# Eight expert shares sent through DRAM and broadcast back by DMA, with a third output bank and another split of the inner blocks

### Which function is being tuned?

```python
x = x + gnn(layernorm(x), x2, adj, adj, ...)       # two branches adj @ x, three layers each, merged
x = x + ffn(layernorm(x), ...)                     # only the half of the rows with the largest weights
x = x + weights(adj) @ (layernorm(x) @ W + B)
x = x + moe(layernorm(x), Wg, bg, W1, b1, W2, b2)

def moe(x, Wg, bg, W1, b1, W2, b2):                # E = 8 experts, K = 2, D = 128, H = 512
    scores = x @ Wg.T + bg
    top, idx = top_k(scores, 2)
    combine = sum(softmax(top)[..., None] * one_hot(idx, 8), axis=-2)
    for e in range(8):
        h = relu(x @ W1[e].T + b1[e])
        y = h @ W2[e].T + b2[e]
        out = out + combine[..., e:e + 1] * y
    return out
```

### Which lines change?

The eight share products, the matrix `pick` and its preparation are gone. The combined shares are transposed once in float32, copied to `cTs`, stored to DRAM (16 KB), and read back by four transfers that each spread two experts' rows over all partitions (512 KB each). Experts' outputs take three banks in turn (5, 0, 7) instead of two. Of the four inner blocks ScalarE evacuates two (2 and 3) instead of one, and VectorE two instead of three. The order of ScalarE's and VectorE's work around experts 2 and 3 changes with it.

```diff
@@ -212,11 +209,13 @@
         w1lo = sb("w1lo", [P, E, HB * P], f32r)
         zhi = sb("zhi", [P, CW], f32r)
         zlo = sb("zlo", [P, CW], f32r)
-        cTs = sb("cTs", [P, CW], f32r)
+        cTs = sb("cTs", [P, CW])
         w2hi = sb("w2hi", [P, E, HB, D], f32r)
         w2lo = sb("w2lo", [P, E, HB, D], f32r)
         cmp = ms[:, 1, 0:15 * T].rearrange("p (s t) -> p s t", s=15)
-        cbs = [ms[:, s, :] for s in range(2)]
+        SG = 2
+        shares = [hspare[:, q * SG * CW:(q + 1) * SG * CW] for q in range(E // SG - 1)] + [ms[:, :, :].rearrange("p b c -> p (b c)")]
+        cbs = [shares[e // SG][:, e % SG * CW:(e % SG + 1) * CW] for e in range(E)]
         gsum = hT[:, HB - 1, :]
         res = hT[:, 2, :].rearrange("p (t d) -> p t d", t=CT)
         yT = z[:, :, :].rearrange("p t d -> p (t d)")
@@ -236,8 +235,8 @@
 
             return HALF[1] if e < 2 else slice(0, CW)
 
-        def share_bank(e):
-            return bank[7 if e < E - 1 else 1]
+        def y_bank(e):
+            return bank[(5, 0, 7)[e % 3]]
 
         def W(name):
             a, b = cols[name]
...
@@ -402,6 +401,11 @@
                 load_weights(u)
             for q in range(E // EG):
                 load_parts(w2hi, w2lo, 1, q, w2_in)
+            sp.wait_ge(cT_ready, 1)
+            sp.dma_start(share_dram[:, :], cTs[0:E, :]).then_inc(share_stored, 16)
+            sp.wait_ge(share_stored, 16)
+            for q in range(E // SG):
+                sp.dma_start(shares[q], share_dram[q * SG:(q + 1) * SG, :].rearrange("e c -> (e c)").partition_broadcast(P)).then_inc(share_in[q], 16)
             sp.wait_ge(out_a_ready, 1)
             sp.dma_start(out_v[:, 0:HT, :], outt[:, 0:HT, :]).then_inc(stored, 16)
             sp.wait_ge(out_ready, 1)
...
@@ -543,19 +547,6 @@
             late_scale(LATE // CT, NC - 1)
             with_ffn(NC - 1)
             late_scale(NC - 1, NC)
-
-            def place_ones():
-
-                pool.memset(cTs[:, :].bitcast(f32), 0.0).then_inc(cT_cleared, 1)
-                pool.wait_ge(xa_used, T)
-                for half, buf in enumerate((outt, x3)):
-                    own.link(pool.memset(buf[:, :, :], 0.0))
-                    own.link(pool.affine_select(out=buf[:, :, :], in_=buf[:, :, :], compare_op=ALU.not_equal, fill=1.0,
-                                                base=-half * E // 2, pattern=[[-1, E // 2], [0, P]], channel_multiplier=1))
-                    pool.affine_select(out=buf[:, :, :], in_=buf[:, :, :], compare_op=ALU.not_equal, fill=1.0,
-                                       base=-E - half * E // 2, pattern=[[-1, E // 2], [0, P]], channel_multiplier=1).then_inc(ones_placed, 1)
-
-            place_ones()
 
             def first_low(e, k):
                 pool.wait_ge(hhi_a, e * HB + k + 1)
@@ -751,10 +742,6 @@
                     act.activation(VM[:, t, 0:D - 1], XU[:, t, 0:D - 1], ACT.Identity, bias=nmr[:, t:t + 1],
                                    scale=rsx[:, t:t + 1]).then_inc(z2_ready, 1)
 
-            for half, buf in enumerate((outt, x3)):
-                act.wait_ge(ones_placed, half + 1)
-                act.activation(pick[:, half * E // 2:(half + 1) * E // 2, :], buf[:, :, :], ACT.Copy).then_inc(pick_ready, 1)
-
             def sum_out(h):
                 act.wait_ge(sum_done, h + 1)
                 act.activation(gsum[:, HALF[h]], bank[(2, 0)[h]][:, HALF[h]], ACT.Copy).then_inc(g_evac, 1)
@@ -786,55 +773,48 @@
             first_half(1)
             experts_copy(1)
 
-            def hidden_high(e, blocks=range(KP)):
+            def hidden_high(e, blocks=range(HF)):
                 if e >= 2:
 
                     act.wait_ge(down2_done, e - 1)
                 h = own_half(e)
                 for k in blocks:
-                    act.wait_ge(hfull_ready, e * KP + k + 1)
+                    act.wait_ge(hfull_ready, e * HF + k + 1)
                     act.activation(hhi[e % 2][:, k, h], hfull[e % 2][:, k, h], ACT.Copy).then_inc(hhi_ready, 1)
 
-            def hidden_last(e):
+            def hidden_late(e, k):
                 h = own_half(e)
-                a = cols["moe_b1"][0] + HB * e + KP
-                act.wait_ge(up2_done, HB * (e + 1))
+                a, n = cols["moe_b1"][0] + HB * e + k, (HB - HF) * e + k - HF + 1
+                act.wait_ge(up2_done, HB * e + k + 1)
                 if e >= 2:
 
-                    act.wait_ge(hlo_last, e - 1)
+                    if k < KP:
+                        act.wait_ge(hlo_ready, KP * (e - 1))
+                    else:
+                        act.wait_ge(hlo_last, e - 1)
                     act.wait_ge(down2_done, e - 1)
-                act.activation(hfull[e % 2][:, KP, h], bank[1 + KP][:, h], ACT.Relu, bias=wp[:, a:a + 1]).then_inc(hfull_last, 1)
-                act.wait_ge(hfull_last, e + 1)
-                act.activation(hhi[e % 2][:, KP, h], hfull[e % 2][:, KP, h], ACT.Copy).then_inc(hhi_last, 1)
-
-            def share(e):
-                act.wait_ge(cb_done, e + 1)
-                if e >= 2:
-
-                    act.wait_ge(y_used, e - 1)
-                act.activation(cbs[e % 2], share_bank(e)[:, :], ACT.Copy).then_inc(cb_ready, 1)
+                act.activation(hfull[e % 2][:, k, h], bank[1 + k][:, h], ACT.Relu, bias=wp[:, a:a + 1]).then_inc(hfull_late, 1)
+                act.wait_ge(hfull_late, n)
+                act.activation(hhi[e % 2][:, k, h], hfull[e % 2][:, k, h], ACT.Copy).then_inc(hhi_ready if k < KP else hhi_last, 1)
 
             hidden_high(0)
-            hidden_last(0)
+            hidden_late(0, 2)
+            hidden_late(0, 3)
             act.preload_act_table_set("exp_and_others")
             act.wait_ge(diff_ready, 1)
             act.activation(pe2[:, :], pd[:, :], ACT.Exp).then_inc(exp_ready, 1)
             hidden_high(1)
-            hidden_last(1)
-            hidden_last(2)
-            hidden_high(2, range(0, 1))
+            hidden_late(1, 2)
+            hidden_late(1, 3)
+            hidden_high(2)
+            hidden_late(2, 2)
             act.wait_ge(cT_done, 1)
-            act.wait_ge(cT_cleared, 1)
-            act.activation(cTs[0:2 * E, :], bank[7][0:2 * E, :], ACT.Copy).then_inc(cT_ready, 1)
-            hidden_high(2, range(1, KP))
-            share(0)
-            for e in range(E):
-                if e:
-                    share(e)
-                if 0 < e < E - 2:
-                    hidden_high(e + 2)
-                if 0 < e < E - 2:
-                    hidden_last(e + 2)
+            act.activation(cTs[0:E, :], bank[7][0:E, :], ACT.Copy).then_inc(cT_ready, 1)
+            hidden_late(2, 3)
+            for e in range(3, E):
+                hidden_high(e)
+                hidden_late(e, 2)
+                hidden_late(e, 3)
 
         @block.vector
         def _(dve):
@@ -1242,7 +1222,7 @@
                 dve.tensor_tensor(zlo[:, HALF[h]], bank[(5, 7)[h]][:, HALF[h]], zhi[:, HALF[h]].bitcast(f32),
                                   ALU.subtract).then_inc(zlo_ready, 1)
 
-            def hidden_full(e, blocks=range(KP)):
+            def hidden_full(e, blocks=range(HF)):
                 if e >= 2:
 
                     dve.wait_ge(hlo_ready, KP * (e - 1))
@@ -1285,21 +1265,18 @@
                 own.link(dve.tensor_tensor(comb[:, :, :], iota8[:, :, :], topf[:, :, 1:2].to_broadcast([P, CT, E]), ALU.is_equal))
                 own.do(dve.tensor_tensor(hot[:, :, :], hot[:, :, :], prob[:, 0, :].unsqueeze(2).to_broadcast([P, CT, E]), ALU.mult))
                 own.link(dve.tensor_tensor(comb[:, :, :], comb[:, :, :], prob[:, 1, :].unsqueeze(2).to_broadcast([P, CT, E]), ALU.mult))
-                own.link(dve.tensor_tensor(comb[:, :, :], comb[:, :, :], hot[:, :, :], ALU.add))
                 last_low(1)
-                own.link(dve.tensor_copy(combr[:, :, :], comb[:, :, :]))
-                dve.tensor_copy(comb2[:, :, 0:E], combr[:, :, :].bitcast(f32)).then_inc(comb_ready, 1)
-                dve.tensor_tensor(comb2[:, :, E:2 * E], comb[:, :, :], combr[:, :, :].bitcast(f32), ALU.subtract).then_inc(comb_ready, 1)
+                dve.tensor_tensor(comb[:, :, :], comb[:, :, :], hot[:, :, :], ALU.add).then_inc(comb_ready, 1)
 
             def combine(e):
                 a = cols["moe_b2"][0] + e
                 dve.wait_ge(down2_done, e + 1)
-                dve.wait_ge(cb_ready, e + 1)
+                dve.wait_ge(share_in[e // SG], 16)
                 if e >= 2:
                     dve.wait_ge(acc_done, e - 1)
                 for m, used in ((slice(0, CW), y_used),) if e < E - 1 else ((HALF[0], y_half), (HALF[1], y_used)):
-                    dve.scalar_tensor_tensor(out=acc[:, m] if e == 0 else scaled[:, m], in0=bank[(5, 0)[e % 2]][:, m], scalar=wp[:, a:a + 1],
-                                             in1=cbs[e % 2][:, m], op0=ALU.add, op1=ALU.mult).then_inc(used, 1)
```

(77 more changed lines are left out.)

### What did one profiled run look like?

The page is one execution under the profiler, slowest core; times in us unless marked ns, Lnnn a source line. Parts: engine busy times, 40 slices in busy tenths (PEclk is TensorE's granted clock), DMA queues, the critical chain, the costliest instruction groups (busy, mean ns, idle before and its releaser), DMA issues.

```text
span 557.3 us, 7163 instructions; the slowest of 8 cores (553.0 to 557.3 us)
## 1 busy us (share of the span) xinstructions
PE 547.5 (98%) x2478; PEld 435.5 (78%) x2478; DVE 407.9 (73%) x776; ACT 346.1 (62%) x510; POOL 186.8 (34%) x175
## 2 busy tenths in 40 slices
PE   8899999999999999999999999999999999999997
PEld 4588878888887888888888888888866665889876
DVE  5565649967778888868786696766559878646897
ACT  3667558866766757756764864455326765728763
POOL 2476659211006032011222110421202341425784
PEclk9999999999999999999999999999999999999999
DMA  8888986898673988996998778795049800950000
GB/s 209 287 298 266 238 309 234 311 311 278 208 277 118 305 281 244 294 326 175 305 297 274 248 275 282 238 270 187 1 144 321 290 1 1 244 210 1 2 1 20
DMA packets 37317, 119.55 MB, mean 215 GB/s; under 512 B 4000, under 2 KB 4768, under 8 KB 37152
## 3 DMA queue, kind: packets, MB, share of 16 engines
q1 hardware_dynamic: 37280, 119.08, 67.3%
HBM read 102.03 MB, written 17.04 MB: 214 GB/s over the span
## 4 chain that ended last, share of the span: by engine, by line
PE 77%; DVE 7%; ACT 5%; DMA 4%; POOL 3%; issue 2%; SPq 1%; ACTq 0%; DVEq 0%; POOLq 0%
PE bank L1334 22%; PE bank L1336 21%; PE bank L1335 21%; PE bank L1417 4%; PE bank L1384 3%; PE bank L1518 3%; DMA raw<-adj_tiles_dram 2%; DMA VM<-x_dram 2%; ACT hT L597 2%; DVE alo L886 1%; ACT ahi L606 1%; PE bank L1374 1%; POOL rs_y L436 1%; DVE XU L1185 1%; DVE hlo L1261 1%
## 5 line engine op out<-in xcount | busy, mean ns | idle before, releaser
L886 DVE TENSOR_TENSOR alo<-raw,ahi 128x1024 fp32r<-128x1024 f32 x127 | 167.0, 1323 | 97.3 <-ACT ahi L606 96.8
L1334 PE MATMUL bank<-ahi,xhi 128*128 128x512 f32 x512 | 202.2, 395 | 3.9 <-DVE alo L886 3.5
L606 ACT ACTIVATE ahi<-raw 128x1024 fp32r<-128x1024 f32 x127 | 133.4, 1056 | 114.5 <-PE bank L1336 105.9
L1335 PE MATMUL bank<-alo,xhi 128*128 128x512 f32 x512 | 199.5, 390 | 0.0
L1336 PE MATMUL bank<-ahi,xlo 128*128 128x512 f32 x512 | 199.4, 389 | 0.0
L1334 PEld LDWEIGHTS bank<-ahi,xhi 128*128 128x128 f32 x512 | 96.1, 188 | 27.1 <-DVE alo L886 5.6
L1336 PEld LDWEIGHTS bank<-ahi,xlo 128*128 128x128 f32 x512 | 96.1, 188 | 20.5
L1335 PEld LDWEIGHTS bank<-alo,xhi 128*128 128x128 f32 x512 | 96.2, 188 | 20.3 <-issue 0.7
L492 POOL TENSOR_SCALAR rs_v<-mv 128x4 f32<-128x4 f32 x7 | 4.2, 607 | 151.4 <-DVE mv L936 151.4
L516 POOL TENSOR_TENSOR phi<-stage,cp 128x512 fp32r<-128x512 f32 x16 | 21.8, 1365 | 86.6 <-DMA stage<-moe_w_dram 86.6
L579 POOL TENSOR_TENSOR hlo<-hfull,hhi 128x512 fp32r<-128x512 f32 (+1 forms) x24 | 31.1, 1325 | 9.6 <-ACT hhi L796 9.6
(11 more groups left out here) (247 smaller groups left out, 814.8 us busy)
## 6 DMA issues: line engine op xcount, KB each, us to landing
raw<-adj_tiles_dram SPq DMA_DIRECT2D x127, 512.0 KB, 6.6
sens<-adj_tiles_dram SPq DMA_DIRECT2D x16, 512.0 KB, 7.3
sens_dram<-sens SPq DMA_DIRECT2D x16, 512.0 KB, 8.9
wt<-sens_dram SPq DMA_DIRECT2D x8, 1024.0 KB, 11.3
stage<-moe_w_dram SPq DMA_DIRECT2D x16, 256.0 KB, 6.5
parts_dram<-phi SPq DMA_DIRECT2D x16, 256.0 KB, 6.8
parts_dram<-plo SPq DMA_DIRECT2D x16, 256.0 KB, 7.7
w1hi<-parts_dram SPq DMA_DIRECT2D x4, 512.0 KB, 20.6
```

Of the source, the lines that this page charges most:

```text
L606: act.activation(ahi[n % R1][:, :], raw[n % A1][:, :], ACT.Copy).then_inc(hi_ready, 1)
L886: dve.tensor_tensor(alo[n % R1][:, :], raw[n % A1][:, :], ahi[n % R1][:, :].bitcast(f32), ALU.subtract).then_inc(lo_ready, 1)
L1334: pe.matmul(dst, whi, mhi, start=start, stop=False)
L1335: pe.matmul(dst, whi, mlo, start=False, stop=False)
```

### How long did it take before?

| what | value |
|---|---|
| median of 3 runs | 558.16 us |
| the profiled execution's own time | 559.04 us |
| its span on the slowest core (1 of 8; the others 553.0 to 557.1) | 557.3 us |
| PE, DVE, ACT, POOL busy over the span | 98%, 73%, 62%, 34% |
| PE, DVE, ACT, POOL busy from 530 to 540 us | 9.79, 9.05, 6.15, 8.19 of 10 us |
| share products (L1607) | 8, each 396 ns busy |
| start of the last pair of them to the start of the next product | 548.55 to 549.01 us |
| start of the second of them to the start of the next product | 521.99 to 522.46 us |
| expert 3's output layer: start of its 9th product to that of its 10th | 530.08 to 530.67 us |
| output of expert 7: its 7th product (third block) starts | 550.43 us |

### Did it help?

Change in run time: +0.2%.

The kernel after takes 560.23 us (median of 20 runs), the kernel before 558.86 us in the same 20 pairs. The ratio is 1.002, 95% interval 1.0012 to 1.0028. That is slower, by 0.7 to 1.6 us.

The account below looks back on a forecast made before the run. The prediction took TensorE, never idle for long, to set the expert stage's pace. Minus 1.4, plus 0.8, plus 1.7, less about 0.6 us gave about +0.5; a little off for lighter VectorE gave 558.5 us, range 557.0 to 560.0.

Parts of the forecast that it names:

- no change beyond 0.2%: Whole kernel: the time stays within 0.2% of the kernel before, the sum being about +0.5 us; chance 0.51.
- Removed products, 0.23 us each and 1.8 us in all: Expert stage, TensorE: eight share products disappear, each costing 0.23 us, 1.8 us in all.
- 0.6 us of waits between products that the kernel before had, gone: Expert stage, TensorE: about 0.6 us of waits between products in the kernel before is taken off the sum.
- The last two products buy little, because of GpSimd: Expert 7: GpSimd's three subtractions, 4.70 us, already end just when the third block wants them; 1.4 us of gain is left.
- ScalarE's order delays the copy of the shares by 1.1 us and TensorE's fourth block of expert 3's inner layer by 0.8 us: ScalarE around expert 2: shares copied at about 521.1 instead of 519.97 us; TensorE waits about 0.8 us for the fourth block.
- The store, 1.9 us: Shares' way to DRAM: the store takes 1.9 us to landing, taken from the output's store.
- The broadcast, 3.5 us or more: Shares' way back from DRAM: a 512 KB broadcast takes an estimated 3.5 us or more; shares arrive near 526.8.
- VectorE in program order loses 1.7 us in expert 3: Expert 3's down product wants the last low part at about 530.4 and gets it at about 532.1: 1.7 us lost.
- The 5.3 us: VectorE after the shares arrive: two scalings, an addition, two evacuations and the last low part take 5.3 us.
- 0.7 us won back later: Later experts: only 0.7 us of the gain comes back from the later removed products.
- The way to the other side: Store and broadcast land within 4 us of the copy, expert 3 waits for nothing, time 557.0 us; faster had chance 0.26.

Follow-up runs that it names:

- the shares at hand: Kernel after with the eight scalings fed from zT, already in SBUF, without waiting for the shares; store and broadcasts still run: 557.19 us, ratio 0.996 to the kernel before.

### Why was the prediction right on the mechanism and short on two terms?

**The measured outcome.** The change made the kernel slower by 0.2% (ratio 1.002, 1.0012 to 1.0028), and the main cause is the round trip of the expert shares through DRAM, for which VectorE, and then TensorE, waits. With everything kept, the store and the broadcasts too, but VectorE's scalings of the experts' outputs fed from a tile already in SBUF (which makes the result wrong), the ratio to the kernel before was 0.996. The round trip thus costs about 0.6%, some 3 us, and the rest of the change wins about 0.4%. The prediction gave 558.5 us with 557.0 to 560.0, "no change beyond 0.2%" as the likeliest, and a slower kernel 0.23. From the 558.16 us it started with, that is 0.3 us more; measured were 0.7 to 1.6 us more. So the sum was short by some 0.8 us, and the outcome lies at the edge of the range and of the 0.2%. That it is not further off is in part luck, as errors of both signs follow. "The stage" below runs from the start of the gate scores' products to the last store.

**Removed products, 0.23 us each and 1.8 us in all.** Right in size: the one behind expert 3's output layer took 0.23 us from its start to the next product's. With the shares at hand the stage took 42.7 instead of 44.5 us, also 1.8 us less, but that is a net of several terms and no measure of this one.

**0.6 us of waits between products that the kernel before had, gone.** Roughly right. With the shares at hand expert 3's output layer took 2.74 us in place of 3.21, so 0.5 us went. The 0.59 us that the prediction read between two starts holds the product itself, 0.23 us, and so was not all wait; the product behind it added another 0.1 us.

**The last two products buy little, because of GpSimd.** The prediction let GpSimd's three subtractions hold the third block of expert 7's output layer. Right at that point, not at the end. Before, TensorE reached the third block of expert 7's output layer just as GpSimd's three subtractions ended (4.70 us). After, it waited 0.59 us for them; with the shares at hand, the lead over the kernel before fell there from 1.86 to 1.15 us. But 0.6 us came back in the last 4.5 us: VectorE's last low part took about 0.75 us where it took 1.78 us before, so the last addition came sooner, for which TensorE had waited 0.29 us in the kernel before.

**ScalarE's order delays the copy of the shares by 1.1 us and TensorE's fourth block of expert 3's inner layer by 0.8 us.** Right: the copy ended 10.73 us after the start of the gate products in place of 9.50, and TensorE waited 0.73 us. Giving one of ScalarE's two blocks back to VectorE took this wait away and didn't help: ratio 1.0047, and on the four cores with the quickest broadcast a stage of 44.2 us, no less than the 43.9 to 44.1 us of the kernel after.

**The store, 1.9 us.** Too long by 0.4 us: it landed in 1.47 us on the slowest core.

**The broadcast, 3.5 us or more.** This is the larger of the two misses, and the 3.5 us were an estimate for which no source was named. It took 5.90 us on the slowest core, 2.4 us more, and from issue to the first scaling 4.00 to 6.43 us over the eight cores. The prediction priced one transfer of 512 KB, but four are in flight, and the time is set by the slowest core. With the other three issued only when the first had landed, the first one was used 3.46 to 4.87 us after its issue, and the ratio was 0.9994 in place of 1.002. The Trainium skill, "DMA: Bandwidth & Descriptors", section "Anatomy of one DMA", fits a transfer issued by GpSimd as about 2.0 us plus its bytes over 436 GB/s; from that I estimate 3.2 us for 512 KB. The transfers here are issued by SyncE; the quickest core of the run with the first read alone comes near that estimate (3.46 us to first use), the cores of the kernel after, with four in flight, don't (4.00 us at best).

**VectorE in program order loses 1.7 us in expert 3.** The mechanism was right: in VectorE's program order the last low part of expert 3 stands behind the first two scalings, which wait for the shares. The size was short, as the bank was left out, and that is the second miss: the prediction put this wait at nothing without a reason. Expert 3's output goes to the bank that the first scaling must have read, so there are two waits, 1.31 us ahead of the layer and 0.95 us inside it; by starts of products they are 1.48 and 1.32 us, 2.8 in all, against 1.7. The 5.3 us priced from the shares' arrival to the end of that low part was too long (527.90 to about 532.0, 4.1 us): the addition took 0.69 us and the low part 0.68 us where 1.00 and 1.48 were priced. This and the store hid 1.6 us of the miss. With the low part put ahead of the scalings, the inner wait vanished and the one for the bank rose to 1.7 us, and to 2.1 us on the slowest core (ratio 1.0007).

**0.7 us won back later.** Between the starts of the inner layers of experts 5 and 7 the kernel after took 10.89 us, the kernel before 11.39: 0.5 us for two products, as priced.

**The way to the other side.** The prediction named it as store and broadcast landing within 4 us. No core did that in the kernel after; three came within 5.5 to 6.0 us (1.5 of store and 4.0 to 4.5 of broadcast). They had no wait for the bank and still 0.9 us for the low part, and their stage took 43.9 to 44.1 us, 0.5 us less than before. The change wins on the cores where the broadcast is quick, and the metric is the slowest core.

**What neither the prediction nor a first look at the waits counts.** Twice, in other variants, TensorE's clock fell to 1.2 GHz behind such a wait. With the low part put ahead of the scalings, the slowest core waited 2.1 us, its granted clock was then 0.50 for 2 us, and its stage was 1.6 us longer for it; with a block given back to VectorE the slowest core lost some 1.4 us in the same way. In the profiled execution of the kernel after it happened on no core in this stage. Of its other executions only each core's mean clock over the span is known: the slowest core has 0.994 in 3 of 15 executions, against 1 of 21 of the kernel before. Whether a part of the 0.2% comes this way stays open.

Open too is why the broadcast landed later on some cores than on others. In the kernel after these were the cores that entered the stage late, and in the others mostly so; that traffic of other cores is behind it was not tried.

### What carries over to other kernels?

A value sent through DRAM costs two transfers in a row, here 1.5 us and 4 to 6 us (up to 7.8 us in a variant). It is free only if the engine that needs it has other work up to its arrival, in its program order, and if no buffer is freed by the operation that waits; look for both, the wait itself and the bank behind it. When the first of several reads is urgent, issue it alone and the others once it has landed. Price a transfer by the slowest of the cores, as one late core is enough to set the time, and look at TensorE's granted clock behind each longer wait before the extra time is put down to the wait alone.

### What did the runs show of the hardware?

- The landing of the same 512 KB broadcast varied between the cores of one execution: 4.00 to 6.43 us to first use with four in flight, 3.46 to 4.87 us with the first alone. With no transfer on the path, in the kernel before and in the one with the shares at hand, the stage had the same length on all cores within 0.06 us.
- The granted clock of TensorE fell from 1.00 to 0.50 (1.2 GHz) right behind a wait of 2.1 us on one core, and there nine products came 0.43 us apart instead of 0.23. On two cores of another variant it stayed at 1.00 behind a wait of 2.4 us.
- GpSimd's and VectorE's subtractions of the same shape are longer where both engines are at work. In the kernel after, GpSimd's took 3.77 us for three while VectorE stood still, and 4.92 us for three at expert 7, beside VectorE; VectorE's took 0.68 to 0.81 us in five places and 1.51 us in the sixth, which began with 0.96 us of one of GpSimd's still to go (0.3 us or less in the five others). No run changes this alone. The Trainium skill, "SBUF — State Buffer", section "SBUF: two separate sides", says that the two engines share a port pair under an exclusive lock, and that an operation of VectorE with two SBUF inputs takes it too, against one of GpSimd that reads SBUF. The trace agrees in kind:

```profile
518.20 3.77 POOL L570 TENSOR_TENSOR hlo<-hfull,hhi 128x512 fp32r<-128x512 f32 x3 [2.47 <-ACT hhi L783]
...
535.10 1.51 DVE L1241 TENSOR_TENSOR hlo<-hfull,hhi 128x512 fp32r<-128x512 f32 x1
```
